# A post-norm transformer layer on eight cores: another order for the last down-projection chunk, and other queues for the first loads

**Profiler page.** One profiled execution on the slowest core, in us unless ns is written; L12 is line 12 of the kernel. 1 busy time (PEld: TensorE's weight loads), 2 busy tenths in 40 slices (PEclk: granted clock), 3 DMA queues, 4 the chain that ended last, 5 costly groups with the idle time before them and its releaser, 6 DMA issues.

```text
span 2721.3 us, 33338 instructions; the slowest of 8 cores (2716.3 to 2721.3 us)
## 1 busy us (share of the span) xinstructions
PE 2631.2 (97%) x12448; PEld 1205.5 (44%) x12448; DVE 1391.8 (51%) x1675; ACT 668.3 (25%) x820; POOL 221.6 (8%) x420
## 2 busy tenths in 40 slices
PE   8999999688899999999999999999999999999996
PEld 3444444334444444444444444444444444444442
DVE  5634314645677778787777777777740111100112
ACT  4223112335433323233333333332310000100001
POOL 0000000000011111111111111111100000000000
PEclk9999999889999999999999999999999999999998
DMA  8744410333244444444444444444435322652221
GB/s 259 224 118 113 113 50 36 125 120 150 100 149 135 148 136 149 141 145 143 142 147 137 154 134 151 133 141 148 157 128 178 109 93 76 218 178 78 78 78 70
DMA packets 106976, 359.31 MB, mean 132 GB/s; under 512 B 12608, under 2 KB 12864, under 8 KB 98496
## 3 DMA queue, kind: packets, MB, share of 16 engines
q0 software_dynamic: 53760, 209.74, 24.3%
q1 hardware_dynamic: 52192, 147.08, 16.8%
q10 hardware_dynamic: 864, 0.35, 0.1%
HBM read 301.03 MB, written 56.10 MB: 131 GB/s over the span
## 4 chain that ended last, share of the span: by engine, by line
PE 92%; DVE 2%; DVEq 2%; ACT 2%; issue 1%; DMA 0%; ACTq 0%; SPq 0%
PE PSA L969 12%; PE PSA L970 12%; PE PSB L970 12%; PE PSB L969 12%; PE PSA L1008 6%; PE PSA L1007 6%; PE PSB L1007 6%; PE PSB L1008 6%; PE PSA L801 2%; PE PSA L803 2%; PE PSA L802 2%; PE PSB L812 2%; PE PSB L813 2%; PE PSB L811 2%; DVEq L720 2%
## 5 line engine op out<-in xcount | busy, mean ns | idle before, releaser
L392 ACT ACTIVATE QM<-QW 128x1024 f32<-128x1024 f32 x288 | 304.7, 1058 | 633.1 <-DVE WG L572 289.4
L570 DVE SCALAR_TENSOR_TENSOR QW<-QM,QW 128x1024 f32<-128x1024 f32 x288 | 352.9, 1225 | 22.9 <-issue 1.3
L969 PE MATMUL PSA<-XT,WG 128*128 128x512 bf16 x768 | 293.3, 382 | 6.4 <-DVE R L719 3.8
L970 PE MATMUL PSA<-XT,WG 128*128 128x512 bf16 x768 | 293.2, 382 | 0.0
L969 PE MATMUL PSA<-XT,WU 128*128 128x512 bf16 x768 | 291.1, 379 | 0.0
L970 PE MATMUL PSA<-XT,WU 128*128 128x512 bf16 x768 | 291.1, 379 | 0.0
L969 PE MATMUL PSB<-XT,WG 128*128 128x512 bf16 x768 | 291.1, 379 | 0.0
L970 PE MATMUL PSB<-XT,WG 128*128 128x512 bf16 x768 | 291.1, 379 | 0.0
L969 PE MATMUL PSB<-XT,WU 128*128 128x512 bf16 x768 | 291.1, 379 | 0.0
L970 PE MATMUL PSB<-XT,WU 128*128 128x512 bf16 x768 | 291.1, 379 | 0.0
L1007 PE MATMUL PSA<-WD,F 128*128 128x512 bf16 x720 | 272.9, 379 | 0.0
(11 more groups left out here) (161 smaller groups left out, 3363.3 us busy)
## 6 DMA issues: line engine op xcount, KB each, us to landing
QW<-wgate POOLq DMA_DIRECT2D x96, 512.0 KB, 3.9
QW<-wup POOLq DMA_DIRECT2D x96, 512.0 KB, 4.8
QW<-wdown POOLq DMA_DIRECT2D x96, 512.0 KB, 4.0
WD<-sc_d SPq DMA_DIRECT2D x96, 512.0 KB, 3.3
sc_d<-DO POOLq DMA_DIRECT2D x96, 256.0 KB, 2.7
XF<-x_seq_t SPq DMA_DIRECT2D x64, 256.0 KB, 5.3
PRJ<-proj POOLq DMA_DIRECT2D x16, 1024.0 KB, 7.5
sc_f<-FO SPq DMA_DIRECT2D x54, 256.0 KB, 2.0
```

The source lines that it names most:

```text
L392: e.activation(QM[j % 2][:], QW[j % 4][:], AF.Copy, bias=0.0, scale=SHIFT).then_inc(s_qv, 1)
L570: e.scalar_tensor_tensor(w[:], m[:], MAGIC_MIN, w[:], MAXOP, SUB)
L969: e.matmul(b[h], w, XT[h][:, :, 0, d, :], start=d == 0, stop=False)
L970: mm = e.matmul(b[h], w, XT[h][:, :, 1, d, :], start=False, stop=d == DC - 1)
```

**Timings so far.**

- median of 3 runs: 2722.86 us (2722.62 to 3026.41)
- profiled execution: 2722.83 us
- its span, slowest core (3): 2721.3 us (all cores 2716.3 to 2721.3)
- TensorE busy: 2631.2 us (97%)
- VectorE busy: 1391.8 us (51%)
- ScalarE busy: 668.3 us (25%)
- mean granted TensorE clock by core: 0.985 to 0.987
- share of the chain that ended last: PE 92%, DVE 2%, ACT 2%

**Task.**

```python
# x (4, 2048, 2048) f32; 16 heads, 4 K/V groups of 128; I = 6144
Q = x @ WQ.T + bQ
K = (x @ WK.T + bK).reshape(b, t, NG, HS)
V = (x @ WV.T + bV).reshape(b, t, NG, HS)
K = jnp.tile(K, (1, 1, R, 1)).reshape(b, t, NH * HS)
V = jnp.tile(V, (1, 1, R, 1)).reshape(b, t, NH * HS)
scores = jnp.einsum('btd,bsd->bts', Q, K)          # causal mask follows
attn = softmax(scores) / sqrt(HS)
x = layernorm(x + (attn @ V) @ proj)
# wq(w) = w.astype(float8_e4m3fn).astype(f32)
gate = silu((x @ wq(gate_w)) * gate_scale)
up = (x @ wq(up_w)) * up_scale
y = layernorm(x + ((gate * up) @ wq(down_w)) * down_scale)
```

**Patch.** The last chunk (h = 1, c = 3) runs token tile by token tile: all 96 matmuls of tile 0, then of tile 1, and so on. Its 12 loads of weights all lie on chip by then, ten of them in buffers of their own. VectorE waits for each tile by itself, and the last tile is normalized and stored in four pieces of 512 columns. At the start, the first loads of K weights, x and V weights are issued from SyncE, ScalarE and GpSimd; VectorE makes both parts of the first K weights; the first V weights are split after x, and TensorE waits for them only ahead of the first V product. ScalarE runs a one-column copy before the loads of constants.

```diff
+    WDL = WD[0:2] + [at(f"WDL{i}", 106 + 4 * i, [128, 2048], BF16) for i in range(8)] + \
+        [at(f"WDL{i}", 34 + 4 * (i - 8), [128, 2048], BF16) for i in range(8, 10)]
...
     def sy(e):
         for n in range(NX):
             kind, k, d = phase_of(n)
+            if n == 0:
+                e.dma_start(out=WKR[0][:], in_=wkt[0:128, :]).then_inc(s_wr[0], 16)
+                continue
...
-        for dk in range(6, 96):
+        for dk in range(6, 86):
...
+            if dk >= 64 and dk < 74:
+                e.dma_start(out=WDL[dk - 62][:], in_=sc_d[dk - 26]).then_inc(s_wl3, 16)
         y_out(e, 1)
-        e.wait_ge(s_yo, 128)
+        e.wait_ge(s_yo, 16 * 11)
...
     def y_out(e, h):
         for t in range(4):
-            e.wait_ge(s_yn, 4 * h + t + 1)
-            e.dma_start(out=y[4 * h + t], in_=Y[t][:]).then_inc(s_yo, 16)
+            if h and t == 3:
+
+                for c in range(4):
+                    sl = slice(c * 512, (c + 1) * 512)
+                    e.wait_ge(s_yn, 8 + c)
+                    e.dma_start(out=y[7][:, sl], in_=Y[3][:, sl]).then_inc(s_yo, 16)
+            else:
+                e.wait_ge(s_yn, 4 * h + t + 1)
+                e.dma_start(out=y[4 * h + t], in_=Y[t][:]).then_inc(s_yo, 16)
...
     def gp(e):
+        e.dma_start(out=WVR[0][:], in_=wvt[0:128, :]).then_inc(s_wv0, 16)
...
+        e.dma_start(out=XF[0][:], in_=x_seq_t[0:128, 0:512]).then_inc(s_xf[0], 16)
+
+        e.wait_ge(s_zero, 1)
+        e.activation(SD[:, 0:1], R0[:, 0:1], AF.Copy)
         for dst, src in ((IDB, eyeb), (BQR, bq), (BK, bk), (GSC, gsc), (USC, usc), (BVI, bvb)):
...
             e.activation(SQH[n % SQN][:], XF[n % XFN][:], AF.Copy).then_inc(s_xh, 1)
+            if n == 0:
+                e.wait_ge(s_wv0, 16)
+                e.activation(WVH[:, 0:512], WVR[0][:], AF.Copy).then_inc(s_wh, 1)
...
-                e.activation(Y[t][:], Y[t][:], AF.Identity, bias=NMR[:, 4 + t:5 + t], scale=RSTD[:, 4 + t:5 + t]
-                             ).then_inc(s_yn, 1)
+                for c in range(4 if n == 7 else 1):
+                    sl = slice(c * 512, (c + 1) * 512) if n == 7 else slice(0, D)
+                    e.activation(Y[t][:, sl], Y[t][:, sl], AF.Identity, bias=NMR[:, 4 + t:5 + t],
+                                 scale=RSTD[:, 4 + t:5 + t]).then_inc(s_yn, 1)
...
+        e.memset(R0[:], 0.0).then_inc(s_zero, 1)
         for n in range(NX):
+            if n == 0:
+
+                e.wait_ge(s_wr[0], 16)
+                e.tensor_copy(WKH[:, 0:512], WKR[0][:])
+                e.drain()
+                e.tensor_tensor(WKL[:, 0:512], WKR[0][:], WKH[:, 0:512], SUB).then_inc(s_wk0, 1)
+                e.wait_ge(s_xh, 1)
+                e.tensor_tensor(SQL[0][:], XF[0][:], SQH[0][:], SUB).then_inc(s_xl, 1)
+                e.wait_ge(s_wh, 1)
+                e.tensor_tensor(WVL[:, 0:512], WVR[0][:], WVH[:, 0:512], SUB).then_inc(s_wl, 1)
+                continue
...
-                    if t == 3:
+                    if h and c == 3:
+                        e.wait_ge(s_dt, 84 + t + 1)
+                    elif t == 3:
...
-            if n < DC:
+            if n == 0:
+                e.wait_ge(s_wk0, 1)
+            elif n < DC:
                 e.wait_ge(s_wl, n + 1)
...
+                if n == 0:
+                    e.wait_ge(s_wl, 1)
...
+        def last_chunk(b0):
+
+            for t in range(4):
+                for i in range(IC):
+                    g, ii = i // 4, i % 4
+                    if t == 0 and ii == 0:
+                        if g < 2:
+                            e.wait_ge(s_wd[g], 16 * 15)
+                        elif g == 2:
+                            e.wait_ge(s_wl3, 160)
+                    w = WDL[g][:, ii * 512:(ii + 1) * 512]
+                    o = ii * 1024 + t * 128
+                    e.matmul(bank[b0 + t], F1[g][:, o:o + 128], w, start=i == 0, stop=False)
+                    mm = e.matmul(bank[b0 + t], F1[g][:, o + 512:o + 640], w, start=False, stop=i == IC - 1)
+                mm.then_inc(s_dt, 1)
...
+                if h and c == 3:
+                    last_chunk(b0)
+                    continue
```

More of the change, by code:

```diff
@@ L221, in build_program @@
     s_wr = [sem(f"wkv_in{p}") for p in range(WRN)]
+    s_zero = sem("zero_set")
+    s_wv0, s_wk0 = sem("wv0_in"), sem("wk0_split")
     s_wh, s_wl = sem("wkv_hi"), sem("wkv_lo")
@@ L240, in build_program @@
     s_wd = [sem(f"down_in{p}") for p in range(6)]
+    s_wl3 = sem("last_down_in")
     s_dt, s_dm, s_de = sem("down_tile_used"), sem("down_matmul"), sem("down_read")
@@ L415, in ac @@
         for n in range(NX):
-            if n < DC:
-                e.wait_ge(s_wr[n % WRN], 32 * (n // WRN + 1))
+            if n < DC and n:
+                e.wait_ge(s_wr[n % WRN], 32 * (n // WRN + 1) - (16 if n % WRN == 0 else 0))
                 e.activation(WKH[:, n * 512:(n + 1) * 512], WKR[n % WRN][:], AF.Copy)
```

**Estimate beforehand.** TensorE was taken to bound the kernel, leaving gains only before its first and after its last matmul: 14.3 us at the end plus 2.5 at the start, 16.8 of 2722.9, giving 2706 us, range 2702 to 2712.

**Effect.** The edit saved 0.53% of the run time.

| | before | changed |
|---|---|---|
| median | 2722.86 us (2722.62 to 3026.41) | 2708.8 us (2707.86 to 2962.71) |
| ratio, 95% interval | | 0.9947 (0.993 to 0.9963) |
| profiled execution | 2722.83 us | 2707.86 us |
| span, slowest core | 2721.3 us (core 3) | 2706.3 us (cores 0 and 7; shown here: 7) |
| first matmul starts | 10.22 us | 8.59 us |

The ratio leaves out the slow runs, which are the highest of the kernel before and the two highest of the changed one (2806.86 and 2962.71 us; in these two the cores of one die show a granted clock of 0.89 to 0.96 where the others show 0.99). The change makes the kernel 14.1 us faster by the medians (0.5%); the profiled executions differ by 15.0 us. Between the first and the last matmul the two slowest cores need the same time: 2686.85 us before (2697.07 - 10.22), 2686.81 us after (2695.40 - 8.59).

What follows compares the result with a forecast made beforehand.

Steps and rivals of the forecast that it cites:

- The main cause: End of the kernel: running the last chunk token tile by token tile starts VectorE's fourth tile 12.7 us earlier.
- Both terms: The two predicted gains: 14.3 us after the last matmul and 2.5 us before the first.
- 14.3 us at the end: After the last matmul: 12.7 us from the earlier fourth tile and 2 us from storing in pieces, given as 14.3 together.
- 2.5 us at the start: Before the first matmul: the part counted in the sum of a 2.7 us earlier start, most of which should hold.
- The feared losses: Whole kernel: lower granted clock, or three-queue loads delaying step 1 and successors; a 0.7% rate loss would give 2725 us.
- VectorE's walk over four tiles: After the last matmul: three tiles finish under later matmuls, so the fourth starts at 2697.6 instead of 2710.23 us.
- The weights on chip: Last chunk: weights load early through mostly idle DMA engines, and matmuls stay as many and as long.
- Four pieces for the last tile: Last normalization and store: normalization ends about 0.3 us later, final 256 KB store takes 2.0 us against 4.3; gain 2 us.
- from data at about 5.2 us: Kernel start: after data arrives, three VectorE operations bring the first matmul to about 7.5 us, 2.7 us earlier.
- The start's gain: After the first matmul: TensorE would reach step 1's x at 14.7 instead of 17.43 us, so most of it holds.

**Why the prediction was right.**

The forecast was 2706 us in a range of 2702 to 2712; 2708.8 us was measured. The main cause was named rightly. Both terms were too large: 14.3 us at the end, where 13.3 were measured on the slowest cores, and 2.5 us at the start, where 1.6 were. The feared losses did not come: the mean granted clock of the cores is 0.987 to 0.989 after and 0.985 to 0.987 before, and TensorE reaches step 1 of the K and V products at 15.85 us, where it came at 17.43.

**The order by token tile is the main cause: 12.7 us of the 15.0 between the profiled executions (14.1 by the medians).** The prediction said that VectorE's walk over four tiles after the last matmul would shrink to one, because the first three tiles are finished under the matmuls of the next. In the trace of before, the fourth tile's work begins 13.16 us after the last matmul's start, in the changed kernel 0.49 us after it. With that order alone put back, the weights still on chip and the rest as changed, the kernel took 2719.97 us, a ratio of 0.9994 (0.9983 to 1.0005) to the kernel before, where the whole change has 0.9947 (0.993 to 0.9963). Putting the order back costs (0.9994 - 0.9947) x 2722.86 = 12.8 us by the ratios and 11.2 us by the medians (2719.97 - 2708.8). They differ because the kernel before, run again beside this one, took about 2721.3 us in the runs that the ratio takes, 1.5 us less than beside the changed kernel; a difference of times is no surer than that. With the new end and the old start the kernel took 2709.27 us.

**The weights on chip cost nothing and gain nothing that the traces show.** TensorE was busy 2631.2 us before and 2631.5 after, and its stretch from the first to the last matmul was 2686.85 and 2686.81 us. The ten loads of 512 KB that now come earlier are not seen in it. They only make the order possible.

**Four pieces for the last tile: the price was wrong.** The prediction set 4.3 us for the old store against 2.0 us for one of 256 KB, less 0.3 us for ScalarE, and so 2 us; it also added 12.7 and 2 to 14.3 where they make 14.7. Measured on the slowest cores, the stretch from VectorE's start on the last tile to the end shrank from 11.07 to 10.41 us, by 0.7 us. The step that failed was to take two sizes without a row for them, one with no source and one from another store: ScalarE's four instructions cost 0.8 us more than its one (2.93 against 2.10), not 0.3, and from their end to the end of the span it was 2.8 us (2703.51 to 2706.3; a piece lands 2.4 to 2.6 us after its issue), not the 2.0 us of another 256 KB store. With the last tile whole, the end (from the last matmul's start, median of the cores) was 11.5 us against 11.0 in the changed kernel, but 12.0 us in the kernel with the new end alone, which has the pieces. On the slowest core, which sets the time, the pieces ended at 10.7, 10.7, 10.9 and 11.8 us in the four kernels that have them and the new order, against 11.5 for the whole tile: mostly a little sooner, once not. The pieces are worth nothing that the times can show (one run with the whole tile: 2707.65 us).

**The start: 1.5 us for the first matmul where 2.7 was forecast.** The step that failed was "from data at about 5.2 us". In the profile of before ScalarE waits for the V weights until 5.63 us and then never for x, and I read from this that x was there as well. It was not. It was still on its way while ScalarE did its table load and two casts, and landed at 8.0 us on core 7, where the trace has its issue at 1.97 and 6.0 us to landing. A wait that another one hides shows in no idle time; the landing of the transfer shows it. In the changed kernel x lands at 7.0 us and the K weights at 6.6, and the first matmul starts at 8.6 us (median of cores; 10.1 before). The table load of 1.28 us ahead of the data is needed for this: with the early load alone taken out the first matmul started at 10.3 us. That it is enough by itself is not shown, and core 7 speaks against it: x landed 1.0 us sooner there (8.0 to 7.0), and only 0.6 us came from a shorter way from its landing to the first matmul (2.3 to 1.6). An estimate from these numbers for the early table load in the old order of loads: 8.0 + 1.6 = 9.6 us instead of 10.24, since x would land no sooner. The Trainium skill, "ScalarE: Activation LUTs", section "What ACT_TABLE_LOAD costs", has about 1283 ns for the load, and this trace agrees.

**Three queues do not bring the data sooner than one.** That x landed sooner than before comes from its place, issued at 1.06 us and not at 1.97 behind the V weights: as the second load on one queue it landed at 7.2 us. With the first loads on three queues the K weights took 5.5 us to landing on core 7, and 3.2 us with all three on SyncE's queue; x landed at 7.0 and 7.2 us, and the first matmul started at 8.6 and 8.8. The Trainium skill, "DMA: Bandwidth & Descriptors", section "Issuing engines are not separate DMA queues", says that transfers from different issuing engines run on the same 16 DMA engines and interleave, and that only issue time is saved. The traces agree.

**The start's gain seems to last to the last matmul, but in the time it can't be told from the noise.** The K, V and Q steps take as long as before: from the first to the last matmul of x's low part with the V weights it is 411.1 us on core 3 before (15.3 to 426.4) and 411.2 us on core 7 after (13.7 to 424.9). In the seven profiled kernels the median core starts its last matmul at 2692.6 to 2694.0 us where the first came at 8.6 to 9.2, and at 2694.1 to 2694.3 us where it came at 10.1 to 10.3: on average 1.0 us sooner for 1.4 us at the first. Attention and projection, however, differ from core to core by more than the start gives. This view of the kernel before gives TensorE's busy time and, after the count of POOL, the mean granted clock from 427 to 695 us, for cores 3 and 4:

```profile
427.00:695.00 268.00, 218.55 (x1263) 111.50 (x1260) 144.81 (x227) 106.21 (x129) 8.39 (x16) 0.90 0.30 113
...
427.00:695.00 268.00, 214.70 (x1272) 110.49 (x1270) 148.50 (x232) 105.52 (x128) 8.39 (x16) 0.92 0.31 114
```

Core 3, with a mean granted clock of 0.90 of the full 2.4 GHz, needs 273.6 us from its last V product to the first gate product, and core 4, with 0.92, needs 269.4. The metric takes the slowest of eight such cores. The new end without the new start, at 2709.27 us, lies 0.5 us above the whole change by the medians and 1.6 us by the ratios, and neither is outside the intervals. Why a core gets the lower clock there was not looked into.

**What to carry to other kernels.**

Where several PSUM banks are completed together and a serial tail follows each, run the last group bank by bank: the tail shrinks to one bank's, at the price of holding that group's weights on chip. Before pricing an earlier start, list when every input of the first matmul lands, from its issue and its time to landing, and not from idle times: the engine may have been busy with something else until it came. A first table load stays off the path if a one-column instruction calls for it before the data is there.

**What the runs showed of the hardware.**

A tile stored in four pieces ends at different times, and a tile stored whole does not. The whole 1 MB gave an end of 11.46 to 11.57 us on all eight cores. The four pieces of 256 KB gave 10.7 to 12.8 us, and this goes with what the neighbour does: cores were compared as pairs (0 and 1, 2 and 3, and so on) in the four kernels that have the new order and the pieces. In the four pairs whose last matmuls are 2.0 us or more apart the ends are 10.7 to 10.9 us; in the eight pairs with 1.0 us or less between them they are 11.3 to 12.8 us, and in the four pairs between, 1.4 to 1.9 us apart, 10.7 to 11.3 us (each time counts from its own core's first instruction, so the distance is only as good as the cores' common start). The kernel with the old order and the pieces has one pair 3.3 us apart: there only the core that finished later had a short end, 23.3 us, and the earlier one, whose neighbour still stored whole tiles, had 24.3 like the others (24.2 to 24.5). All this is read from the traces; no run moved one core of a pair. The time to landing (minimum, median, maximum of the four pieces) on core 0 of the kernel with its first loads on one queue, whose neighbour is 2.1 us away:

```profile
DMA to landing us min/median/max: 2.3/2.4/2.5
```

and on core 3 of the same execution, whose neighbour ends within 0.13 us:

```profile
DMA to landing us min/median/max: 3.3/3.7/4.3
```

The Trainium skill, "HBM Reference", section "Specifications (TRN2)", says that the two cores of a memory domain share its bandwidth. This would fit if the pairs taken here are those, which no run shows, but the whole tile showed no such spread with pairs as close as 0.4 us, so bandwidth alone hardly explains it. Which part of storing rows of 2 KB instead of 8 KB makes the pair sensitive stays open.
